# A two-layer transformer kernel: a weight load behind the first row maxima, units further forward, small matmuls behind groups of maxima, and reversed last pieces

### What is the reference?

```python
x = LN(x + attn0(x))    # 16 query heads of 8, 4 key heads, causal, inner layer norm, Wo
x = LN(x + moe(x))      # 4 live experts of 704, top 2: silu(x w1) * (x w3), then w2
x = LN(x + attn1(x))    # one head: softmax(Q K^T / 8, causal) V
x = LN(x + ffn1(x))     # h = x W1 + b1; relu(h + phase * w_imag * sin(theta + 0.1 h) * 0.1) W2 + b2
```

### What does the change do?

In element 0 the second weight's load (w1) is issued after the maxima of tile 0 have landed, no longer ahead of them. ScalarE's sine and its two table loads stand ahead of the first maxima's copy; the copies of tiles 1 and 2 and exponentials 0 to 2 stand around the rounding of the weights. GpSimd makes the parts of a tile's maxima ahead of a weight's remainders, not amid them. Units 0, 1 and 2 stand among the groups of tile 2. Six matmuls of 128 columns on zeros follow each group of tiles 1 and 2. From element 1 on, the last eight pieces of the down projection go through the experts in reverse, units 0 and 1 stand behind pieces 29 and 30, exponential 0 waits for piece 27 alone and exponential 5 for all pieces; the copy of the first values stands ahead of the last stage of the layer norm.

```diff
+SOON_UNITS = 3
+N_KEEP = 6
+UNITS_FROM, UNITS_BESIDE, SLOTS_FREE = 28, (29, 30), 5
...
-            for w in (1, 0):
-                if w == 1:
-                    pool.wait_ge(q_late_out, 16 * PARTS)
-                else:
-                    residual_x(0)
-                    pool.wait_ge(q_late_in, 16 * PARTS)
+            def load_up(w):
                 gp.dma_start(stage[:, w], (w1, w3)[w][0:E].rearrange("e d n -> d e n")).then_inc(w_up_in[w], 16)
+            pool.wait_ge(q_late_out, 16 * PARTS)
+            load_up(1)
+            residual_x(0)
+            pool.wait_ge(q_late_in, 16 * PARTS)
...
             max_parts_first(0)
+            pool.wait_ge(m_first[0], 16 * PARTS)
+            load_up(0)
             for n, (w, part) in enumerate(((1, 0), (1, 1), (0, 0), (0, 1))):
+                if part == 0:
+                    max_parts_first(1 + n // 2)
                 pool.wait_ge(w_hi, n + 1)
...
-                    if part == 0 and e == 1:
-                        max_parts_first(1 + n // 2)
...
                 if n == 0 and not first(b):
+                    act.wait_ge(pe_down_free, b)
+                if n == SLOTS_FREE and not first(b):
                     act.wait_ge(pe_down, NT * b)
...
+            act.wait_ge(w_dve, W_TURNS)
+            sc.activation(th[:, 4:6, :], th[:, 2:4, :], ACT.Sin, scale=TURN).then_inc(w_act, 1)
+            load_table(ACT.Exp, 1)
+            max_rows(0, 0)
             for n, (w, piece) in enumerate(highs):
-                if n == 0:
-                    max_rows(0, 0)
                 if n == 2:
-                    act.wait_ge(w_dve, W_TURNS)
-                    sc.activation(th[:, 4:6, :], th[:, 2:4, :], ACT.Sin, scale=TURN).then_inc(w_act, 1)
-                    load_table(ACT.Exp, 1)
                     exps(0, 0)
+                    max_rows(0, 1)
+                    exps(0, 1)
+                    exps(0, 2)
                 act.wait_ge(w_up_in[w], 16)
...
+            max_rows(0, 2)
...
-                            pe.wait_ge(dve_y2, 2 * b)
+                            pe.wait_ge(dve_y2, 2 * b - 1)
                     elif t == 1 and first(b):
                         pe.wait_ge(act_mrow, 3)
+                    elif t == 1:
+                        pe.wait_ge(dve_y2, 2 * b)
...
+                elif t == NT - 1:
+                    e = E - 1 - e
+                first_e, last_e = (E - 1, 0) if t == NT - 1 else (0, E - 1)
...
-                if e == E - 1 and half:
+                if e == last_e and half:
                     last.then_inc(pe_down, 1)
+                elif n == UNITS_FROM - 1:
+                    last.then_inc(pe_down_free, 1)
...
+                def keep_busy(bank=4):
+                    for _ in range(N_KEEP):
+                        mm(ps[:, bank, 0:P], zero_h[:], zero_h[:], start=True, stop=True)
                 for k, j in enumerate(TILE_GROUPS[1]):
                     scores_for_max(0, j)
+                    keep_busy(7)
                     if k == 1:
                         transpose_max(0, 0)
                 for k, j in enumerate(TILE_GROUPS[2]):
                     scores_for_max(0, j)
-                    if k == 2:
-                        exact_unit(0, 0)
-                    if k == 6:
+                    keep_busy(7 if k < 3 else 4)
+                    if k in (2, 5, 7):
+                        exact_unit(0, (2, 5, 7).index(k))
+                    if k == 3:
                         transpose_max(0, 1)
-                        exact_unit(0, 1)
...
-                    if k in (1, 3, 4, 6, 7):
-                        exact_unit(0, 2 + (1, 3, 4, 6, 7).index(k))
+                    if k in (1, 4, 6, 7):
+                        exact_unit(0, 3 + (1, 4, 6, 7).index(k))
...
                         experts_down(prev, n)
+                        if n in UNITS_BESIDE:
+                            exact_unit(b, UNITS_BESIDE.index(n))
...
-                layer_norm(b, back, 1, res, x2, var_x2, root_x2, dve_x2, tiles=(NT - 1,))
+                layer_norm(b, back, 1, res, x2, var_x2, root_x2, dve_x2, range(LN_STAGES - 1), (NT - 1,))
+                uT_out(b + 1, 0)
+                layer_norm(b, back, 1, res, x2, var_x2, root_x2, dve_x2, (LN_STAGES - 1,))
```

More of the change, by code:

```diff
@@ L367, in build @@
         pe_down = sem("pe_down")
+        pe_down_free = sem("pe_down_free")
         pe_x2 = sem("pe_x2")
@@ L898, in element @@
                 for n in range(NQ):
-                    if not (first(b) and n == 0):
+                    if not (first(b) and n < SOON_UNITS):
                         exps(b, n)
[L901 to L904, removed]
                     if first(b) and n == EARLY_UNITS:
@@ L1244, in experts_down @@
                     last = mm(ps[:, DOWN_BANKS[t], cols(e)], hidT[:, EXPERT_TILES[e][j], cols(t)],
-                              down[:, e * (FULL + 1) + j, :], start=(e == 0 and j == 0),
+                              down[:, e * (FULL + 1) + j, :], start=(e == first_e and j == 0),
                               stop=(j == FULL), skip_group_check=True)
-                if e == E - 1 and half:
+                if e == last_e and half:
                     last.then_inc(pe_down, 1)
+                elif n == UNITS_FROM - 1:
+                    last.then_inc(pe_down_free, 1)
             def project1(b, k):
@@ L1390, in first_tiles @@
                         transpose_max(0, 2)
-                    if k == 7:
+                    if k == 6:
                         values(0, 1)
-                    if k in (1, 3, 4, 6, 7):
-                        exact_unit(0, 2 + (1, 3, 4, 6, 7).index(k))
+                    if k in (1, 4, 6, 7):
+                        exact_unit(0, 3 + (1, 4, 6, 7).index(k))
                 pe.wait_ge(w_out, 32)
@@ L1441, in element @@
                         experts_down(prev, n)
+                        if n in UNITS_BESIDE:
+                            exact_unit(b, UNITS_BESIDE.index(n))
                 for n in range(0 if first(b) else NQ):
-                    exact_unit(b, n)
+                    if n >= len(UNITS_BESIDE):
+                        exact_unit(b, n)
                     for step in range(NS - 1):
@@ L1955, in element @@
                     norm_x2(prev)
-                uT_out(b, 0)
                 if first(b):
+                    uT_out(b, 0)
                     uT_out(b, 1)
```

### What did one profiled run look like?

One profiled execution on the slowest core, in us unless ns is written; L12 is line 12 of the kernel. 1 busy time (PEld: TensorE's weight loads), 2 busy tenths in 40 slices (PEclk: granted clock), 3 DMA queues, 4 the chain that ended last, 5 costly groups with the idle time before them and its releaser, 6 DMA issues.

```text
span 505.9 us, 8256 instructions
## 1 busy us (share of the span) xinstructions
PE 477.3 (94%) x3151; PEld 349.9 (69%) x3151; DVE 351.7 (70%) x883; ACT 244.0 (48%) x403; POOL 86.5 (17%) x135
## 2 busy tenths in 40 slices
PE   9879979999999999999999999999999799999985
PEld 6533338888844478889844478889844387899865
DVE  6558546469945688589945688589945668554677
ACT  5475855430068658430068658430068638530364
POOL 6385410000013130000013130000013110000111
PEclk9979999999999999999999999999999989999999
DMA  2910504300000014010000015000000000000000
GB/s 66 273 71 2 158 13 97 68 2 1 2 3 1 0 41 117 1 43 1 2 4 1 0 41 117 1 21 1 3 4 0 1 0 3 0 22 1 2 0 22
DMA packets 15899, 15.27 MB, mean 30 GB/s; under 512 B 4446, under 2 KB 14500, under 8 KB 15572
## 3 DMA queue, kind: packets, MB, share of 16 engines
q1 hardware_dynamic: 15316, 11.87, 9.5%
q0 software_dynamic: 544, 2.88, 1.6%
HBM read 11.73 MB, written 2.82 MB: 29 GB/s over the span
## 4 chain that ended last, share of the span: by engine, by line
PE 70%; DVE 16%; ACT 6%; issue 3%; POOL 2%; DMA 1%; SPq 0%; POOLq 0%; DVEq 0%; ACTq 0%
PE ps L1244 13%; PE ps L1030 8%; PE ps L1032 8%; PE ps L1031 8%; PE ps L1173 7%; DVE negmax L1668 6%; PE ps L1147 6%; PE ps L1076 5%; ACT hidT L773 3%; PE ps L1072 2%; PE ps L1336 2%; PE ps L1146 1%; POOL ln_s L625 1%; PE ps L1310 1%; DMA q_head<-mparts 1%
## 5 line engine op out<-in xcount | busy, mean ns | idle before, releaser
L1668 DVE TENSOR_REDUCE negmax<-ps 128x2 f32<-128x768 f32 (+3 forms) x88 | 96.6, 1125 | 18.1 <-PE ps L1076 16.8
L773 ACT ACTIVATE hidT<-ps 128x1024 f32<-128x1024 f32 x80 | 78.8, 1028 | 44.3 <-PE ps L1147 44.1
L1244 PE MATMUL ps<-down,hidT 128*128 128x128 f32 x768 | 97.7, 275 | 0.0
L1244 PEld LDWEIGHTS ps<-down,hidT 128*128 128x128 f32 x768 | 94.7, 191 | 1.5
L1776 DVE TENSOR_TENSOR hidT<-silu,ps 128x512 f32<-128x512 f32 x88 | 59.4, 685 | 38.6 <-PE ps L1032 31.8
L804 ACT ACTIVATE silu<-ps 128x512 f32<-128x512 f32 x88 | 52.3, 598 | 54.1 <-PE ps L1032 53.9
L625 POOL TENSOR_TENSOR ln_s<-ln_s,power 128x1 f32<-128x1 f32 (+2 forms) x33 | 23.8, 722 | 313.4 <-DVE ln_s L1615 244.2
L1030 PE MATMUL ps<-x_hi,up_hi 128*128 128x512 f32 x176 | 70.8, 402 | 1.9 <-DVE x_lo L1730 1.1
L1032 PE MATMUL ps<-x_hi,up_lo 128*128 128x512 f32 x176 | 68.8, 391 | 0.0
L1031 PE MATMUL ps<-x_lo,up_hi 128*128 128x512 f32 x176 | 68.7, 390 | 0.0
L1076 PE MATMUL ps<-kstack,q_rest 96*128 96x256 bf16 (+2 forms) x192 | 51.8, 337 | 0.0
(11 more groups left out here) (263 smaller groups left out, 714.7 us busy)
## 6 DMA issues: line engine op xcount, KB each, us to landing
q_rest<-q_scr SPq DMA_DIRECT2D x12, 288.0 KB
hidT<-in_L_ffn_w POOLq DMA_DIRECT2D x2, 1408.0 KB, 10.1
down<-in_L_ffn_w SPq DMA_DIRECT2D x4, 320.0 KB, 3.8
q_scr<-qparts SPq DMA_DIRECT2D x12, 96.0 KB, 2.2
xin<-in_L_attn_x SPq DMA_DIRECT2D x4, 256.0 KB, 3.1
q_head<-q_scr SPq DMA_DIRECT2D x9, 96.0 KB
kstack<-k_scr SPq DMA_DIRECT2D x27, 32.0 KB
out<-y SPq DMA_DIRECT2D x3, 256.0 KB, 2.3
```

The costliest lines, as they stand in the source:

```text
L773: sc.activation(probs[:, slot(n), :].rearrange("p (a n) -> p a n", a=2), ps[:, pair:pair + 2, :], ACT.Exp, scale=SCALE0).then_inc(act_exp, 1)
L1244: last = mm(ps[:, DOWN_BANKS[t], cols(e)], hidT[:, EXPERT_TILES[e][j], cols(t)], down[:, e * (FULL + 1) + j, :], start=(e == 0 and j == 0) ...
L1668: ve.tensor_reduce(negmax[:, qt, h0:h0 + 2 * hn].rearrange("p (a h) -> p a h", a=2), ps[:, pair:pair + 2, 0:hn * n].rearrange("p a (h n) - ...
```

### How fast was the old version?

| what | us |
|---|---|
| time, median of 3 runs | 508.33 (506.93 to 508.87) |
| profiled execution: time, span | 507.63, 505.9 |
| TensorE busy (matmuls) | 477.3 (94%) |
| VectorE busy | 351.7 (70%) |
| ScalarE busy | 244.0 (48%) |
| GpSimd busy | 86.5 (17%) |
| chain that ended last: TensorE, VectorE, ScalarE | 70%, 16%, 6% |
| TensorE busy in 20 to 40, 60 to 70, 70 to 80 us | 15.76, 8.25, 8.42 |
| TensorE busy in 140 to 150 us | 9.75 |

### What happened to the run time?

New time over old: 0.9956, so close to no change.

The changed kernel takes 505.31 us (median of 12 runs, 504.4 to 510.8) against 508.46 us of the kernel before in the same comparison (12 runs, 506.28 to 510.44). The ratio is 0.9956 with a 95% interval of 0.9936 to 0.9977: faster by 0.44%, 3.15 us where 4.2 were forecast, and inside the stated range.

The account below looks back on a forecast made before the run. TensorE was taken to bound the kernel nearly everywhere except the first element's front. From 508.3 us, 2.7 us for the front and 1.5 us for elements 1 to 3 came off, giving 504.1 us, range 500.5 to 507.3.

Parts of the forecast that it names:

- the stated range: Whole kernel: predicted time between 500.5 and 507.3 us, around 504.1 us.
- Elements 1 to 3: Start of exponentials in elements 1 to 3: about 1.5 us sooner, counted as 0.5 us for each element, 1.5 us in all.
- The front's size: First element's front: earlier maxima, moved table loads and earlier unit 2 win back 2.7 us of 5.0 us.
- The sum: Whole kernel: 508.3 us less 2.7 us for the front and 1.5 us for elements 1 to 3 gives 504.1 us.
- two stands of VectorE: Element 0's front: VectorE idles 3.02 us before 31.00 and 1.95 us before 36.85, 5.0 us on the path.
- The forecast stall of 1 to 2 us at unit 2: Tile 2 of element 0: TensorE waits if tile 1's maxima, beside the moved load, take 6.5 us.
- the way to 509 us: Front: tile 1's maxima wait out the load, unit 2 stalls to about 38 us, 2 us lost; no separate chance given.
- The small matmuls fit the slack: Tile 2 of element 0: six small matmuls cost 0.36 us, about each group's slack under VectorE's 0.9 us.
- the class that was given 0.24: Whole kernel: time within 0.5% of the kernel before, chance 0.24.

### Why was the prediction nearly right, and what it missed?

The main cause of the gain: the row maxima of tile 0 no longer travel beside a 1,408 KB weight load. They land after some 3.5 us, not 6.6, the first exact unit (unit 0) starts without a wait, and VectorE's last maxima of element 0 end 28.71 us after the start of its first, not 30.89. With the load alone put back ahead of them that stretch, called the front here, took 30.22 us, so the moved load is worth 1.51 of these 2.18 us; the other 0.67 us (the order on ScalarE, the places of the units, the clock) were not separated. Elements 1 to 3 gain another 1.15 us, of which undoing the change there (two units among the last pieces, these pieces in reverse, an earlier copy of the first values) took back the 0.99 us of elements 1 and 2. A fall of TensorE's clock at the start of element 0's experts takes 1.58 us back. What remains is 1.75 us from the first maxima to the last store; 0.56 us of start-up, which the change does not touch, make up the 2.3 us between the two profiled runs. The medians differ by 3.15 us.

In the total time the put-back load did not show: that kernel's ratio to the kernel before was 0.995 (0.9918 to 0.9982), the changed kernel's is 0.9956. In the profiled run with the load put back the clock did not fall at the experts. Two traces without that fall show the difference: from the first maxima to the last store it took 483.26 us with the load put back and 481.60 us with the load moved and one late gap filled, 1.66 us less.

**The front's size (2.7 us of 5.0 forecast): right mechanism, 0.5 us too high.** The sum took two stands of VectorE, 3.02 and 1.95 us, as time on the path, and expected about half back. It measured 2.18 us. VectorE still stands 0.63 and 0.60 us behind units 0 and 1, which now lie between the groups of tile 2, and 1.28 us behind unit 2, which waits for tile 1's maxima. The forecast stall of 1 to 2 us at unit 2, from tile 1's maxima travelling beside the moved load, measured 0.40 us: these maxima took 4.2 us (28.91 to 33.07), not 6.5. They did land only after the load's traffic had ended, which the prediction named as the way to 509 us; but this traffic fell from 160 to 18 GB/s at 31.50 us already, and did not hold unit 2 to 38 us. In the kernel before, too, the traffic beside tile 0's maxima fell from 298 to 11 GB/s at 27.75 us, and the maxima released unit 0 at 29.15 us. The traces bear this out in part at most: the maxima are slowed beside the load (6.6 us against 3.5 us without), but finish behind it in both kernels.

**The small matmuls fit the slack: confirmed.** Six of them, set behind each group of scores, take 0.34 us (26.27 to 26.61), forecast at 0.36. Without them the front took 28.81 us; with them alone in the kernel before it took 31.02 against 30.89. They neither gained nor cost anything that shows in the front, though the clock did fall at 25 to 30 us where they were missing. That the low clock in 30 to 37 us was what cost the front is ruled out for the most part: with the load put back the clock was full in 20 to 40 us and the front still took 30.22 us.

**Elements 1 to 3 (0.5 us each): right in two, too high in the third.** They gained 0.48, 0.51 and 0.16 us. With that part undone, elements 1 and 2 took 113.90 us again, as before the change, and element 3 only 0.05 us more than with it. TensorE's busy time in 140 to 150 us went from 9.75 to 10.00 and the first exponential came after 4.49 us of idleness, not 5.83.

**What failed: the sum took the front's gain as kept to the end.** It looked at the clock in the front only. Behind the attention of element 0 TensorE has five gaps of 0.26 to 0.99 us between 62 and 71.5 us, and both kernels have them, but of these two only the changed one's clock then dropped to 1.2 GHz, for some 3.4 us at the first expert matmuls. The lead went from 2.74 to 1.14 us. From the last maxima of element 0 to the first of element 1 it takes 60.6 us in eight traces without this fall, and 62.15 and 62.19 us in the two with it. With sixteen 128-column matmuls on zeros in the last gap alone, the clock stayed at 2.4 GHz and element 0 took 89.27 us, not 90.90 (one execution). A second fall, in 400 to 410 us at element 3's experts (granted clock 0.83), stands in both kernels and largely cancels between them. The Trainium skill's page "TensorE: Matmul & The Clock Gate", section "Part 1: The HAM clock gate", says that the gate has only two levels and that "activity releases the throttle"; the trace agrees on the levels, with 512-column matmuls 0.42 us apart at the low level and 0.23 us at the high one. By an estimate from these rows, without this fall the changed kernel's profiled run would have taken near 503.7 us, and the forecast of 504.1 us would have been too high by a little, not too low by 1.2 us.

That the forecast came so near is partly luck. Its terms were too high by 0.5 us (front), 0.35 us (elements 1 to 3) and 1.58 us (the fall), so the traces hold 1.75 of the 4.2 us that it counted. The medians differ by 3.15 us because of two things that the sum does not hold: the earlier start of the changed kernel's profiled run (0.56 us), and the profiled run of the kernel before, which was 0.8 us under its median.

The forecast gave a chance of 0.67 to a gain of over 0.5%; the ratio of 0.9956 lies just short of it, in the class that was given 0.24, and its interval covers both sides.

What stays open: why the same gaps pulled the clock down in the changed kernel and in the one with elements 1 to 3 undone, but not in the kernel before, nor in those with the load early or without the small matmuls. With gaps filled, both traces without a late transfer had no fall; as the fall also stayed away in traces with all gaps unfilled, one execution each does not show that the filling was the reason. Nor did a longer wait decide it alone: some 2 us of waiting for the maxima, with the small matmuls in place, went with a fall in the kernel before plus these matmuls (0.70 in 30 to 35 us) and with none in the changed kernel with the load put back (1.00 in 20 to 40 us).

### What carries over to other kernels?

A small transfer that other engines wait for should be issued, and landed, before a large load is started, if the load has slack: here the load was needed some 10 us later and the maxima at once. A gain in one stage should be followed mark by mark to the end of the kernel, as a stage behind it can give part of it back. A few matmuls on zeros in gaps that are idle anyway are worth a try: where the late gaps were filled the 1.6 us were not lost, though it takes more executions to show that the filling did it.

### What was unexpected of the hardware?

In the changed kernel the clock fell after a stretch in which no gap of TensorE was over 0.99 us (TensorE busy 8.05 of 10 us in 60 to 70 us); with 0.9 us of filling in one gap it stayed full, and with the same gaps unfilled it stayed full in the kernel before. An early transfer between the queries' two layouts kept TensorE waiting 3.15 and 4.43 us in two traces, of kernels that do not touch it, against at most 0.55 us in the others, and behind it the clock was low (0.66 in 20 to 30 us in both). Those two runs took 508.46 and 508.85 us; whether the other long runs are of this kind, no trace shows.
